# Column order of the projection in a fused mixture-of-experts convolution kernel

**Trace summary.** The page is one execution under the profiler, slowest core; times in us unless marked ns, Lnnn a source line. Parts: engine busy times, 40 slices in busy tenths (PEclk is TensorE's granted clock), DMA queues, the critical chain, the costliest instruction groups (busy, mean ns, idle before and its releaser), DMA issues.

```text
span 1822.1 us, 33418 instructions
## 1 busy us (share of the span) xinstructions
PE 1769.7 (97%) x11684; PEld 783.1 (43%) x11684; DVE 1592.0 (87%) x1476; ACT 1569.0 (86%) x1890; POOL 1291.7 (71%) x948
## 2 busy tenths in 40 slices
PE   4799999999999999999999999999999999999997
PEld 1344444444444444444444444444444444444442
DVE  1889989899898989989989898988989899898895
ACT  4998898888888988988988988988988988888873
POOL 1877777777767767777777777777777777777672
PEclk9999999999999999999999999999999999999999
DMA  6756767667676766867667676766767667666552
GB/s 216 228 197 201 244 214 228 220 220 220 221 235 203 238 219 196 250 210 229 216 213 232 215 230 215 234 209 217 237 205 241 217 204 244 191 215 199 180 187 104
DMA packets 207671, 391.45 MB, mean 215 GB/s; under 512 B 23056, under 2 KB 154128, under 8 KB 199312
## 3 DMA queue, kind: packets, MB, share of 16 engines
q1 hardware_dynamic: 207504, 389.31, 67.0%
HBM read 185.80 MB, written 67.11 MB: 139 GB/s over the span
## 4 chain that ended last, share of the span: by engine, by line
PE 93%; DVE 3%; ACT 1%; issue 1%; DMA 1%; SPq 0%; POOL 0%; DVEq 0%; ACTq 0%; POOLq 0%
PE mm L895 26%; PE mm L907 24%; PE mm L829 24%; PE mm L843 13%; PE mm L867 7%; DVE acc L755 2%; DMA x_sum<-x 1%; ACT prod L612 0%; PE mm L925 0%; DMA sel<-experts 0%; PE mm L916 0%; DVE x_d L781 0%; ACT h L635 0%; ACT x_sum L554 0%; ACT h L585 0%
## 5 line engine op out<-in xcount | busy, mean ns | idle before, releaser
L438 POOL TENSOR_TENSOR part_sum<-part_sum,prod 128x1008 f32<-128x1008 f32 (+3 forms) x512 | 1189.0, 2322 | 461.2 <-ACT prod L612 435.9
L755 DVE SCALAR_TENSOR_TENSOR acc<-h,sel,acc 128x1008 f32<-128x1008 f32 (+3 forms) x1024 | 1249.7, 1259 | 16.1 <-ACT h L585 7.0
L612 ACT ACTIVATE prod<-h,sel 128x1008 f32<-128x1008 f32 (+3 forms) x512 | 569.1, 1126 | 0.0
L829 PE MATMUL mm<-x_d,sel 128*128 128x512 f32 x1024 | 484.7, 597 | 19.5 <-DMA sel<-experts 10.3
L895 PE MATMUL mm<-h,proj_w 128*128 128x512 f32 x1024 | 484.6, 626 | 4.0 <-ACT h L635 2.9
L585 ACT ACTIVATE h<-mm,sel 128x1024 f32<-128x1024 f32 x192 | 231.0, 1203 | 109.1 <-PE mm L829 109.0
L829 PEld LDWEIGHTS mm<-x_d,sel 128*128 128x128 f32 x1024 | 195.8, 192 | 292.9 <-issue 244.4
L895 PEld LDWEIGHTS mm<-h,proj_w 128*128 128x128 f32 x1024 | 189.4, 190 | 248.2 <-issue 244.6
L907 PE MATMUL mm<-out_s,pw_s 128*128 128x512 f32 x512 | 247.3, 605 | 5.8 <-ACT out_s L661 4.2
L907 PE MATMUL mm<-out_d,pw_s 128*128 128x512 f32 x512 | 240.6, 592 | 0.0
L635 ACT ACTIVATE h<-acc,sel 128x1024 f32<-128x1024 f32 x128 | 153.9, 1202 | 14.5 <-DVE acc L755 12.8
(11 more groups left out here) (61 smaller groups left out, 874.2 us busy)
## 6 DMA issues: line engine op xcount, KB each, us to landing
x_slot<-xs SPq DMA_DIRECT2D x64, 1056.0 KB, 5.5
h_slot<-h_rows SPq DMA_DIRECT2D x512, 132.0 KB, 2.7
x_sum<-x SPq DMA_DIRECT2D x64, 512.0 KB, 6.7
x_d<-x SPq DMA_DIRECT2D x64, 512.0 KB, 4.3
h<-conv_out SPq DMA_DIRECT2D x256, 128.0 KB, 2.2
h2s<-sconv_out SPq DMA_DIRECT2D x256, 128.0 KB, 2.0
x_res<-x SPq DMA_DIRECT2D x64, 512.0 KB, 3.9
out<-x_res SPq DMA_DIRECT2D x64, 512.0 KB, 2.9
```

The costliest lines, as they stand in the source:

```text
L438: nc.gpsimd.tensor_tensor(total, total, prod[:, (n - 1) % PRODS, rows, x0:x1], ALU.add).then_inc(pool_add, 1)
L612: nc.scalar.activation(dst[:, r0 - ROWS * c:r1 - ROWS * c, x0:x1], h[:, POOL_BLOCK, r0 + dy:r1 + dy, x0 + dx:x1 + dx], ACT.Copy, scale=wei ...
L755: nc.vector.scalar_tensor_tensor(dst, src, w, dst, ALU.mult, ALU.add).then_inc(dve_tap[b], 1)
L829: mmul = nc.tensor.matmul(ps[:, HALF * n:HALF * (n + 1)], weights(par, b // 2, X_EXP + P * (b % 2), P), x_d[:, par, ROWS * c + ROWS // 2 * ...
```

**Timings so far.**

| what | value |
|---|---|
| median of 3 runs | 1824.02 us (1823.7 to 1825.31) |
| profiled execution's own time | 1823.94 us |
| its span | 1822.1 us |
| TensorE products busy | 1769.7 us (97%) |
| VectorE busy | 1592.0 us (87%) |
| ScalarE busy | 1569.0 us (86%) |
| GpSimd busy | 1291.7 us (71%) |
| chain that ended last | PE 93%, DVE 3%, ACT 1%, issue 1%, DMA 1% |
| longest idle sums of ScalarE | 109.0 us at L585 and 70.9 us at L661, both for TensorE |

**Task.**

```
x_s, x_d = x[:, :128], x[:, 128:]                      # x is (16, 256, 64, 64) f32
h = silu(dwconv3(x_s, sw_dw) * sbn1_s + sbn1_b)        # shared path
out_s = silu(conv1x1(h, sw_pw) * sbn2_s + sbn2_b)
gate = top-2-of-4 weights from softmax(router(mean(x_d)))
def expert(e):
    h = silu(conv1x1(x_d, ew_exp[e]) * e1s + e1b)      # 128 -> 256 channels
    h = silu(dwconv3(h, ew_dw[e]) * e2s + e2b)
    return conv1x1(h, ew_proj[e]) * e3s + e3b + x_d    # 256 -> 128
out_d = sum over e of gate[e] * expert(e)
out = conv1x1(concat(out_s, out_d), pw) * bn_s + bn_b + x
```

**Patch.** The three natural blocks of the projection are written in quarter order when ScalarE evicts them, in two instructions for the two row parities, the odd one first. The projection and the shared product then read plain runs, and their outputs are in quarter order too. The shared eviction (two instructions) and VectorE's expert sum (four instead of two) put the pixels back into natural order. Semaphore counts follow.

```diff
-        def by_parity(t):
-            return t.rearrange("p (m o x) -> p o m x", o=2, x=W)
-        def natural(t, o):
-            return t.rearrange("p (o q m x) -> p o m x q", o=2, q=2, m=PAIRS)[:, o]
+        def quarters(t):
+            return t.rearrange("p (m o x q) -> p o q m x", o=2, q=2, x=CPAIRS)
+        def run_of(t):
+            return t.rearrange("p (o q m x) -> p o q m x", o=2, q=2, x=CPAIRS)
...
-                nc.scalar.activation(h2[:, b, :], src.rearrange("p y w -> p (y w)"), ACT.Silu,
-                                     bias=weights(par, b // 2, X_B2 + b % 2), scale=weights(par, b // 2, X_S2 + b % 2)
-                                     ).then_inc(act_h2[b], 1)
+                src = quarters(src.rearrange("p y w -> p (y w)"))
+                for o in (1, 0):
+                    nc.scalar.activation(run_of(h2[:, b])[:, o], src[:, o], ACT.Silu, bias=weights(par, b // 2, X_B2 + b % 2),
+                                         scale=weights(par, b // 2, X_S2 + b % 2)).then_inc(act_h2[b], 1)
...
-                nc.scalar.activation(by_parity(out_s[:]), mm[plan[("spw", k)][0]][:].rearrange("p (o m x) -> p o m x", o=2, x=W),
-                                     ACT.Silu,
-                                     bias=stat[:, S_SBN + 1:S_SBN + 2], scale=stat[:, S_SBN:S_SBN + 1]
-                                     ).then_inc(act_outs, 1)
+                for o in range(2):
+                    nc.scalar.activation(quarters(out_s[:])[:, o], run_of(mm[plan[("spw", k)][0]][:])[:, o], ACT.Silu,
+                                         bias=stat[:, S_SBN + 1:S_SBN + 2], scale=stat[:, S_SBN:S_SBN + 1]
+                                         ).then_inc(act_outs, 1)
...
-                src = mm[plan[("proj", k)][0]][:, HALF * half:HALF * (half + 1)].rearrange("p (m w) -> p m w", w=W)
-                nc.vector.scalar_tensor_tensor(by_parity(out_d[:])[:, half],
-                                               x_d[:, par, ROWS * c + half:ROWS * (c + 1):2, :], gate_sum[:, par, :], src,
-                                               ALU.mult, ALU.add).then_inc(dve_outd, 1)
+                chunk = x_d[:, par, ROWS * c:ROWS * (c + 1), :].rearrange("p y w -> p (y w)")
+                for q in range(2):
+                    nc.vector.scalar_tensor_tensor(quarters(out_d[:])[:, half, q], quarters(chunk)[:, half, q],
+                                                   gate_sum[:, par, :], run_of(mm[plan[("proj", k)][0]][:])[:, half, q],
+                                                   ALU.mult, ALU.add).then_inc(dve_outd, 1)
...
-                    mmul = nc.tensor.matmul(ps[:, HALF * o:HALF * (o + 1)], stat[:, S_SPW:S_SPW + P], natural(h2s[:], o),
+                    mmul = nc.tensor.matmul(ps[:, HALF * o:HALF * (o + 1)], stat[:, S_SPW:S_SPW + P], h2s[:, HALF * o:HALF * (o + 1)],
...
-                            pe.wait_ge(act_h2[b], k + 1)
-                        src = by_parity(h2[:, b])[:, half]
-                        if b == PE_BLOCK:
-                            src = natural(h2[:, b], half)
+                            pe.wait_ge(act_h2[b], 2 * k + 2 - half)
+                        src = h2[:, b, cols]
```

More of the change, by code:

```diff
@@ L276, in moe_conv_kernel @@
             "logit": lambda k: (dve_route, N_DVE * (k // CHUNKS) + 5),
-            "proj": lambda k: (dve_outd, 2 * (k + 1)),
+            "proj": lambda k: (dve_outd, 4 * (k + 1)),
             "final": lambda m, k: (dve_out[m], k + 1),
@@ L281, in moe_conv_kernel @@
             "sconv": lambda k: (act_sconv, PARTS * (k + 1)),
-            "spw": lambda k: (act_outs, k + 1),
+            "spw": lambda k: (act_outs, 2 * (k + 1)),
         }
@@ L508, in route @@
                     if i_static >= 2:
-                        pool.wait_ge(dve_outd, 2 * CHUNKS * (i_static - 1))
+                        pool.wait_ge(dve_outd, 4 * CHUNKS * (i_static - 1))
                     halves(gate_sum[:, par, :], gate[:, par, :])
@@ L602, in product @@
                     if k >= 2:
-                        act.wait_ge(act_h2[POOL_BLOCK], k - 1)
+                        act.wait_ge(act_h2[POOL_BLOCK], 2 * (k - 1))
                     dst = part_sum[:, k % 2]
@@ L620, in center @@
                 if k >= 1:
-                    act.wait_ge(act_h2[b], k)
+                    act.wait_ge(act_h2[b], 2 * k)
                 nc.scalar.activation(acc[b][:], h[:, b, ROWS * c:ROWS * (c + 1), :], ACT.Copy,
@@ L744, in tap @@
                     if k >= 1:
-                        dve.wait_ge(act_h2[b], k)
+                        dve.wait_ge(act_h2[b], 2 * k)
                     nc.vector.tensor_scalar(dst, src, w, None, ALU.mult).then_inc(dve_tap[b], 1)
@@ L778, in output @@
                 else:
-                    dve.wait_ge(dve_outd, 2 * (k + 1))
+                    dve.wait_ge(dve_outd, 4 * (k + 1))
                     place = x_d[:, par, ROWS * c:ROWS * (c + 1), :].rearrange("p y w -> p (y w)")
@@ L901, in final @@
                 pe.wait_ge(*drained(("final", m, k)))
-                pe.wait_ge(act_outs, k + 1)
+                pe.wait_ge(act_outs, 2 * (k + 1))
                 for half, src in enumerate((out_s, out_d)):
                     if half == 1:
-                        pe.wait_ge(dve_outd, 2 * (k + 1))
+                        pe.wait_ge(dve_outd, 4 * (k + 1))
                     for n in range(2):
```

**Forecast.** The prediction took TensorE, 97% busy, to bound the kernel. Reads gave 0.89 us a step, less 0.35 for delayed evictions: 0.54 us, 35 us over 64 steps, hence 1789 us, range 1768 to 1812.

**Effect.** Change in run time: -1.6%.

The changed kernel took 1794.72 us (median, 1792.95 to 1796.08), beside 1824.66 us for the kernel before: a ratio of 0.9835 with a 95% interval of 0.9818 to 0.9852, a gain of 29.9 us. The forecast was 1789 us, a gain of 35.

A forecast was written before the change was run, and what follows sets the result against it.

The forecast's parts named there:

- What the reads cost: Strided reads in TensorE's shared product (27 us) and projection (30 us): reading plain runs gives back 57 us, 0.89 us a step.
- all of it on the path: The whole 57 us from plain reads on TensorE, 0.89 us a step, was claimed to shorten the span.
- The shared eviction on TensorE's path: ScalarE's shared eviction, made a pair, ends 0.25 us later and delays the final product on TensorE by about 0.25 us.
- the third term: On ScalarE, the expert eviction behind the shared one makes the hidden block's next eviction late, priced at 0.1 us a step.
- The slack: ScalarE's slack of about 3.9 us a step shrinks to about 2; VectorE's 0.92 us wait takes up its longer sum.
- VectorE's sum in four parts: VectorE's expert sum goes from two instructions of 0.75 us to four of an estimated 0.48 us, taken up by a wait.
- Slower through ScalarE: Longer evictions make ScalarE pace the step, with strided reads above 0.9 us a step together: about 1832 us; chance of slower 0.06.

**Why the prediction was right, and which of its terms was not.**

**The main cause.** The kernel became 29.9 us faster (1824.66 to 1794.72 us) because TensorE, 97% busy before and after, no longer reads a view that alternates between two quarters of a tile. With only the products' reads made plain, and every eviction and sum as before, the kernel took 1783.73 us, beside 1823.3 for the kernel before. The difference of 39.6 us is the reads' worth in this kernel; some 10 us of it went back to one longer eviction.

**What the reads cost was right for a step, and too much for the kernel.** The prediction took 57 us from the means of the products: 703 ns for the shared product and 626 for the projection, against 597 for a plain read. The traces show 0.44 us a step less in each of the two (7.41 to 6.97 us and 2.16 to 1.72 us), 64 x 0.88 = 56 us. But the prediction put "all of it on the path", in each of the 64 steps, and the reads alone gained 39.6. The Trainium skill, in "SBUF — State Buffer", section "Door 1: The DMA port swizzle", says that consecutive accesses to one 16-byte line of SBUF run at full bandwidth, with two hits or more on a line, and that an access that crosses to a new line pays a penalty. The trace agrees in direction: a view that jumps 1 KB at every element costs 18% more by the records (703 against 597 ns).

**The shared eviction on TensorE's path was right.** It was forecast to delay the final product by 0.25 us, since the product started exactly when its input was there, 16 us over 64 steps. The groups around it grew by 0.13 and 0.07 us, 0.20 together. With this one eviction back in one instruction the kernel took 1784.71 us, 10.0 us less. That is 50 steps x 0.20 us, not 64, because the 14 marking steps did not follow.

**The step that failed is the third term, and with it "all on the path".** The prediction spread 0.1 us over all steps for expert evictions that come late on ScalarE. They cost nothing: with the three pairs in one instruction each, ScalarE had 51 us less to do and the kernel took 1794.03 us, 0.7 us from the changed kernel's time. What came in their place are steps that gained nothing at all, above all the 14 that mark an image's chosen experts. In such a step of the changed kernel VectorE's list runs without a gap to the residual's output, and TensorE needs the accumulator that this output leaves. The step lasted 27.42 us before and 27.43 after, while the three other kinds, of 27.37, 27.65 and 27.68 us, fell to 26.69, 26.98 and 27.02; the prediction reckoned with one step of about 27.7 us for all. With the marking done for the first image only, the changed kernel's step fell to 26.70 us and its time to 1782.97, 11.7 us less. The same edit in the kernel before changed nothing (1823.01 us, ratio 1.000), because there TensorE's own work filled the step.

**Why that step could not get shorter.** These are lines of a marking step of the kernel before, its marking at L721:

```profile
931.94 7.57 PE L895 MATMUL mm<-h,proj_w 128*128 128x512 f32 x16
...
938.15 4.81 POOL L438 TENSOR_TENSOR part_sum<-part_sum,prod 128x1008 f32<-128x1008 f32 x2
...
939.55 0.75 DVE L768 SCALAR_TENSOR_TENSOR out_d<-x_d,gate_sum,mm 128x512 f32<-128x512 f32 x1 [0.30 <-PE mm L895]
940.22 1.21 DVE L755 SCALAR_TENSOR_TENSOR acc<-h,sel,acc 128x960 f32<-128x960 f32 x1
941.35 1.63 DVE L721 TENSOR_TENSOR hit<-rank,stat 128x8 f32<-128x8 f32 x1
...
950.22 1.96 PE L843 MATMUL mm<-x_slot,stat 64*32 64x256 f32 x64
```

The marking ends at 942.98, 0.02 us behind GpSimd's addition (938.15 + 4.81 = 942.96) and 11.04 us after the projection's start, and the products that need the output's accumulator start 18.28 us after it. In the marking steps of the changed kernel and of the one with plain reads alone these two distances are the same (11.02 to 11.07 us and 18.27 to 18.32 us). So an earlier end of the projection made the marking longer and brought nothing behind it forward. What holds GpSimd's addition at this distance from the projection was not tried.

**Why a sum of the right size came out by chance.** The forecast was 57 - 16 - 6 = 35 us, for the reads, the shared eviction and the late expert evictions. The runs show 56 us for the reads, less 12 in the 14 marking steps (14 x 0.88), less 4 in the last four steps, less 10 for the shared eviction, 30 in all. The eviction was priced 6 us too high and 6 us stood for evictions that cost nothing; the 16 us of steps that gained nothing stood nowhere. The forecast of 1789 us was so only 6 us off. The slack was summed over whole steps, 3.9 us for ScalarE, and VectorE's was judged by one wait of 0.92 us in a step that does not mark; in the marking step above, this wait was 0.30 us already.

**VectorE's sum in four parts was priced right**, at 0.48 us a part as estimated (mean 480 ns), and it cost the steps nothing: with the reads alone, where the sum has two parts, and with the changed kernel's shared eviction whole, where it has four, all four kinds of step agree within 0.03 us.

**Slower through ScalarE** was the way in which the forecast might have failed, at 1832 us. It did not come: ScalarE got 1.15 us a step more to do (1.0 forecast) and went to 92% busy, and only one of its four longer evictions is felt.

**The books.** With the shared eviction whole and the marking once, the changed kernel took 1771.05 us, and every kind of step is 0.88 to 0.93 us shorter than before; nothing else in the steady steps is left to explain. The last four steps, to the end of the span, took 92.7 us before and 92.7 in that kernel, 93.7 with the reads alone and 94.0 in the changed kernel: there TensorE waits for other engines, so they gain nothing, 4 x 0.88 = 3.5 us that the forecast counted. In the changed kernel TensorE waited 1.69 us for out_s and 2.15 us for x_res near the end, and behind these waits, at 1740 to 1780 us, the granted clock was 0.91 on average, where it was 0.99 to 1.00 in the last 80 us of before; single final products took 1062 ns against 592, which points to the lower of its two levels (1.2 and 2.4 GHz). What this clock cost was not isolated. The first projection starts at 79.8 us in the changed kernel and at 78.4 before; over all eight profiled runs it lies between 76.1 and 79.8 us, so this difference is within the spread.

**What to carry to other kernels.**

Where one engine is full, price a view by the mean of the same product with and without it; moving the reorder to an engine with slack pays, if the eviction that the full engine waits for is known and kept short: here the reads gave 39.6 us, and the one eviction on the path took 10.0 back. Do this sum for each kind of step and not for the average one: a step with extra work on a second engine can already stand at its limit, and takes the whole gain. The test is cheap: take the extra work out of the kernel before and after. It cost nothing in one and 11.7 us in the other.

**What the runs showed of the hardware that was not expected.**

An instruction of VectorE over 8 columns with both inputs in SBUF took 0.17 us for the first image, where GpSimd had no additions to do yet, and a median of 1.79 us in the changed kernel. From the second image on it lasted until GpSimd's running addition ended: 928.41 against 928.38 in one step of the changed kernel, 919.46 against 919.44 in one with the plain reads alone, and 0.02 to 0.04 us behind it in every such image of both and of the kernel before. Its length follows from when it starts (mean 1531 ns before, 1666 after the change, 1879 with plain reads alone), so VectorE cannot gain ahead of it. The convolution's taps on VectorE, whose second tensor lies in an accumulator in PSUM and not in SBUF, took 1267 ns after the change and 1268 before. The Trainium skill states the rule in "SBUF — State Buffer", section "Who interferes with whom": a VectorE instruction with two SBUF inputs contends with a GpSimd instruction that reads SBUF, over a shared port pair that is an exclusive lock, and the order of issue decides which of them is blocked. This trace agrees, with 0.17 against 1.79 us.

Cutting an eviction in two cost ScalarE less than twice the record of a half: a pair of 128x512 took 1.45 to 1.53 us from the accumulators, each record about 0.8 us, as the second starts before the first has ended. Whole, the same eviction took 1.21 us.
